# Attention kernel: early exponentials of one unit, global maximum on TensorE, reordered first two output units

## The diff under test

The exponentials of unit 0 are taken in the scores phase, during the last scores unit, with an interim maximum over all scores but those of the last unit (its negative, the bias, is `neg_early`). GpSimd makes that interim maximum global, within the scores phase. At the start of the output phase the final maximum goes over the partitions by TensorE: a product with the identity turns the column into a row, VectorE reduces the row, and a product with a row of minus ones gives the negated maximum to all partitions. Unit 0 stays scaled by the interim maximum; the small constant in its denominator is multiplied by exp(maximum - interim maximum), `rise`. Three constants (`sel_sum`, `part`, `eye`) are loaded in the scores phase. Units 0 and 1 multiply the first two tiles of 128 queries in pairs, tile of keys by tile of keys; the spreads and sums within them stand at other places, and the first group of four units is unrolled from the loop.

In the scores phase (ScalarE, VectorE and GpSimd):

```diff
+                    if last and u == UNITS - 1 and p >= NP // 2:
+                        early_exps(p - NP // 2)
+            def early_exps(i):
+                if i == 0:
+                    act.wait_ge(early_done, 1)
+                    act.wait_ge(s_masked, NU * NP)
+                e = s32[:, 0, :, :].rearrange("r (a b) t -> r a b t", a=2)[:, :, i:i + 1, :]
+                act.activation(e, e, ACT.Exp, bias=neg_early[:, 0:1])
...
+            def take_early_max(k):
+                dve.wait_ge(least_steps, 2 * B + 1)
+                dve.tensor_scalar(key_max[:, :], least[:, :], -1.0, MASKED, ALU.mult, ALU.add).then_inc(key_max_done, 1)
+                dve.wait_ge(key_max_done, 1)
+                dve.wait_ge(max_steps, k + 3)
+                dve.tensor_tensor(early_max[:, :], score_max[:, :], key_max[:, :], ALU.max).then_inc(early_local, 1)
...
+                    if last and u == UNITS - 1 and p == 0:
+                        take_early_max(n * NP)
+                    if last and u == UNITS - 1 and p == 3:
+                        dve.wait_ge(early_global, 1)
+                        dve.tensor_scalar(neg_early[:, :], key_max[:, :], -1.0, None, ALU.mult).then_inc(early_done, 1)
...
             raise_max(NU * NP, NP)
+            dve.wait_ge(max_steps, NU * NP + 3)
+            dve.tensor_tensor(score_max[:, :], score_max[:, :], early_max[:, :], ALU.max).then_inc(all_seen, 1)
+
+        @block.gpsimd
+        def _(pool):
+            pool.wait_ge(early_local, 1)
+            pool.partition_all_reduce(key_max[:, :], early_max[:, :], P, bass.bass_isa.ReduceOp.max)\
+                .then_inc(early_global, 1)
```

In the output phase, the orders of TensorE:

```diff
-        spread_at = {(0, 2): 0, (0, 5): 1, (1, 0): 2, (1, 3): 3, (1, 6): 4, (2, 1): 5, (2, 4): 6, (2, 7): 7}
-        sums_at = (1, 7)
+        def products(first, u):
+            if first and u < 2:
+                return [(t, p) for p in range(NP) for t in range(2)] + [(t, p) for t in range(2, TB) for p in range(NP)]
+            return [(t, p) for t in range(TB) for p in range(NP)]
+        def spread_at(first, u):
+            if first and u < 2:
+                return ({19: 0, 21: 1, 23: 2, 25: 3, 27: 4, 29: 5, 31: 6}, {14: 0, 16: 1, 18: 2, 20: 3, 23: 4, 25: 5, 28: 6, 31: 7})[u]
+            return {2: 0, 5: 1, 8: 2, 11: 3, 14: 4, 17: 5, 20: 6, 23: 7}
+        def sums_at(first, u):
+            return (30, 24)[u] if first and u < 2 else 15
...
-                for t in range(TB):
-                    pe.wait_ge(bo_filled, n * TB + t + 1)
-                    for p in range(NP):
+                for k, (t, p) in enumerate(products(first, u)):
+                    if p == 0:
+                        pe.wait_ge(bo_filled, n * TB + t + 1)
+                    if more and k in spread_at(first, u):
+                        spread(n + 1, 1 - s, spread_at(first, u)[k])
+                    if more2 and k == sums_at(first, u):
+                        sums(n + 2, s)
+                    if t == 0:
+                        pe.wait_ge(p_lo_done, n * NP + p + 1 + RBANKS)
+                        if first and u == 0 and p + RBANKS < NP:
+                            spread(0, 0, p + RBANKS)
+                        if first and u == 1 and p == 1:
+                            spread(n, s, NP - 1)
...
-            for o in ps_o:
-                mm = pe.matmul(o[:, :], sel_bc[:, 0, 0, :], sel_bc[:, 0:2, :, :].rearrange("r p t k -> r (p t k)"),
-                               start=True, stop=True)
-            mm.then_inc(o_written, 1)
-            pe.wait_ge(sum_in, 32)
+            pe.matmul(ps_bc[0][0:1, 0:P], score_max[:, 0:1], eye[:, :], start=True, stop=True).then_inc(max_turned, 1)
+            for o in ps_o[0:2]:
+                write_once(o)
+            pe.wait_ge(max_found, 1)
+            pe.matmul(ps_bc[0][:, P:P + 1], minus_ones[0:1, :], max_one[0:1, 0:1], start=True, stop=True)\
+              .then_inc(max_spread, 1)
             sums(0, 0)
-            for p in range(NP):
+            for o in ps_o[2:4]:
+                write_once(o)
+            for p in range(RBANKS):
                 spread(0, 0, p)
             sums(1, 1)
-            with pe.Fori(0, NG - 1) as g:
-                group(g, False)
-            group(NG - 1, True)
+            group(0, True, False)
+            with pe.Fori(1, NG - 1) as g:
+                group(g, False, False)
+            group(NG - 1, False, True)
```

ScalarE and VectorE at the start of the output phase, and the unit orders:

```diff
+            def quarter_exps(i):
+                e = s32[:, 1, :, :].rearrange("r (a b) t -> r a b t", a=2)[:, :, i:i + 1, :]
+                done = act.activation(e, e, ACT.Exp, bias=neg_max[:, 0:1])
+                if i % 2 == 1:
+                    done.then_inc(exp_done, 1)
+            act.sem_inc(exp_done, 2)
             act.wait_ge(max_done, 1)
-            exps(0, 0, 0)
-            exps(0, 0, 1)
-            exps(1, 1, 0)
-            exps(1, 1, 1)
+            act.activation(rise[:, :], neg_max[:, :], ACT.Exp, bias=neg_early[:, 0:1], scale=-1.0).then_inc(rise_done, 1)
+            quarter_exps(0)
+            quarter_exps(1)
+            act.wait_ge(bo_in, 16)
+            first_fill(0)
             r_first(0)
+            first_fill(1)
             r_second(0)
-            act.wait_ge(affine_in, 48)
-            act.wait_ge(o_written, 1)
-            for p in range(NP):
+            quarter_exps(2)
+            round_p(0, 0, 0)
+            quarter_exps(3)
+            round_p(0, 0, 1)
+            first_fill(2)
+            round_p(0, 0, 2)
+            first_fill(3)
+            for p in range(3, NP):
                 round_p(0, 0, p)
...
+                    invert_at, second_at = ((6, None), (5, 6))[u] if first and u < 2 else (3, 5)
...
-            dve.tensor_scalar(key_max[:, :], least[:, :], -1.0, MASKED, ALU.mult, ALU.add).then_inc(key_max_done, 1)
-            dve.wait_ge(key_max_done, 1)
-            dve.tensor_tensor(score_max[:, :], score_max[:, :], key_max[:, :], ALU.max).then_inc(max_local, 1)
-            dve.wait_ge(max_global, 1)
-            dve.tensor_scalar(neg_max[:, :], key_max[:, :], -1.0, None, ALU.mult).then_inc(max_done, 1)
-            dve.wait_ge(sum_in, 32)
-            invert(0)
+            dve.wait_ge(max_turned, 1)
+            dve.tensor_reduce(max_one[0:1, 0:1], ps_bc[0][0:1, 0:P], axis=AX.X, op=ALU.max).then_inc(max_found, 1)
+            dve.wait_ge(max_spread, 1)
+            dve.tensor_scalar(neg_max[:, :], ps_bc[0][:, P:P + 1], 1.0, None, ALU.mult).then_inc(max_done, 1)
+
+            dve.wait_ge(rise_done, 1)
+            dve.tensor_scalar(tiny_first[:, :], rise[:, :], TINY, None, ALU.mult).then_inc(tiny_done, 1)
+            dve.wait_ge(tiny_done, 1)
+            invert(0, tiny_first[:, 0:1])
```

More of the change, by code:

```diff
@@ L45, in build @@
 def build(nc, xT, x, ctxT, maskT, wk, wqT, wv, wo, bk, bq, bv, bo, gamma, beta,
-          sel_sum_d, sel_bc_d, part_d, out):
+          sel_sum_d, sel_bc_d, part_d, eye_d, out):
     scores_d = nc.dram_tensor("scores", (NU - UB, P, NP * TT), F32, kind="Internal").ap()
@@ L59, in build @@
         score_max, key_max, neg_max = sb("score_max", [P, 1]), sb("key_max", [P, 1]), sb("neg_max", [P, 1])
+        early_max, neg_early = sb("early_max", [P, 1]), sb("neg_early", [P, 1])
+        part = sb("part", [P, 2])
+        eye, minus_ones = sb("eye", [P, P]), sb("minus_ones", [1, P])
         scores_phase(nc, xT, ctxT, maskT, wk, wqT, wv, wo, bk, bq, bv, sel_bc_d, scores_d, u_d,
-                     s32, sel_bc, score_max, least)
-        output_phase(nc, x, scores_d, u_d, bo, gamma, beta, sel_sum_d, part_d, out,
-                     s32, sel_sum, sel_bc, score_max, least, key_max, neg_max)
+                     s32, sel_bc, score_max, least, key_max, early_max, neg_early,
+                     ((sel_sum[:, :, :], sel_sum_d), (part[:, :], part_d), (eye[:, :], eye_d)), minus_ones)
+        output_phase(nc, x, scores_d, u_d, bo, gamma, beta, out,
+                     s32, sel_sum, sel_bc, part, eye, minus_ones, score_max, neg_max, neg_early)
 def split_product(pe, out, lhs, rhs, first, last):
@@ L136, in scores_phase @@
 def scores_phase(nc, xT, ctxT, maskT, wk, wqT, wv, wo, bk, bq, bv, sel_bc_d, scores_d, u_d,
-                 s32, sel_bc, score_max, least):
+                 s32, sel_bc, score_max, least, key_max, early_max, neg_early, constants, minus_ones):
     with ExitStack() as ctx:
@@ L190, in scores_phase @@
         least_steps, max_steps = sem("least_steps"), sem("max_steps")
+        constants_in, key_max_done = sem("constants_in"), sem("key_max_done")
+        early_local, early_global, early_done = sem("early_local"), sem("early_global"), sem("early_done")
+        all_seen = sem("all_seen")
         s_stored = [sem(f"s_stored{i}") for i in range(2)]
@@ L310, in group @@
                         load_sel()
+                        for to, of in constants:
+                            sp.dma_start(to, of).then_inc(constants_in, 16)
                     if u == 1:
@@ L327, in _ @@
                 sp.wait_ge(u_stored[i], 32 * (2 * NG))
```

(133 more changed lines are left out.)

## The computation

```python
qh = (q @ Wq + bq).reshape(Bn, Tq, H, DK)
kh = (k @ Wk + bk).reshape(Bn, Tk, H, DK)
vh = (v @ Wv + bv).reshape(Bn, Tk, H, DK)
attn = jnp.einsum('bqhd,bkhd->hbqk', qh, kh)
attn = attn * mask[None]
attn = attn - jnp.max(attn)
attn = jnp.exp(attn) * mask[None]
attn = attn / (jnp.sum(attn, axis=-1, keepdims=True) + 1e-15)
out = jnp.einsum('hbqk,bkhd->bqhd', attn, vh).reshape(Bn, Tq, H * DK)
out = out @ Wo + bo
x = out + residual
# then mean, variance over the last axis, (x - mu) / sqrt(var + 1e-5) * gamma + beta
```

## Where the time went without the edit

| | before |
|---|---|
| time, median of 3 runs | 1731.3 us (1730.97 to 1731.58) |
| profiled execution: its own time / its span | 1729.62 us / 1727.8 us |
| TensorE busy | 1666.0 us, 96% of the span |
| VectorE busy | 1157.9 us, 67% |
| ScalarE busy | 945.0 us, 55% |
| GpSimd busy | 419.0 us, 24% |

### One profiled run, no edit

How to read it: one execution, slowest core, us unless ns; L and a number is a source line. 1 busy time by engine, 2 the same in 40 slices (tenths; PEclk the granted TensorE clock), 3 DMA queues, 4 the chain that set the end, 5 groups by cost and what they waited for, 6 DMA issues and landing times. The chain is left out here.

```text
span 1727.8 us, 31110 instructions
## 1 busy us (share of the span) xinstructions
PE 1666.0 (96%) x11011; PEld 848.1 (49%) x11012; DVE 1157.9 (67%) x2362; ACT 945.0 (55%) x1417; POOL 419.0 (24%) x519
## 2 busy tenths in 40 slices
PE   4999999999999999999995999999999999999997
PEld 4435556465464654645542444444444444444443
DVE  7665555665556655566545887878787877887774
ACT  7755555555545555455544555555564556555542
POOL 0000000000000000000000555555555555555556
PEclk8999999999999999999997999999999999999999
DMA  7455354452644526445236456655655456555621
GB/s 232 147 200 172 119 211 161 161 188 103 225 147 175 188 84 243 140 172 193 74 146 223 159 199 243 231 215 193 234 223 190 190 221 243 218 209 204 243 107 65
DMA packets 81469, 315.01 MB, mean 182 GB/s; under 512 B 5392, under 2 KB 9616, under 8 KB 71696
## 3 DMA queue, kind: packets, MB, share of 16 engines
q1 hardware_dynamic: 81424, 314.41, 49.7%
HBM read 184.37 MB, written 130.02 MB: 182 GB/s over the span
## 5 line engine op out<-in xcount | busy, mean ns | idle before, releaser
L70 PE MATMUL ps_s<-x_hi,g_hi 128*128 128x512 f16 x1024 | 389.7, 381 | 7.5 <-ACT s L509 7.4
L72 PE MATMUL ps_s<-x_hi,g_lo 128*128 128x512 f16 x1024 | 389.3, 380 | 0.0
L71 PE MATMUL ps_s<-x_lo,g_hi 128*128 128x512 f16 x1024 | 389.3, 380 | 0.0
L79 PE MATMUL ps_o<-u,p_hi 128*128 128x512 f16 x1024 | 388.4, 379 | 0.0
L80 PE MATMUL ps_o<-u,p_hi 128*128 128x512 f16 x1024 | 388.1, 379 | 0.0
L81 PE MATMUL ps_o<-u,p_lo 128*128 128x512 f16 x1024 | 388.1, 379 | 0.0
L509 ACT ACTIVATE s<-ps_s,c_bias 128x512 f32<-128x512 f32 x256 | 176.0, 688 | 309.5 <-PE ps_s L72 306.3
L631 DVE TENSOR_TENSOR score_max<-score_max,tile_max 128x1 f32<-128x1 f32 x257 | 40.8, 159 | 315.6 <-ACT s L509 313.8
L898 ACT ACTIVATE p_hi<-ps_bc 128x512 f16<-128x512 f32 x256 | 149.4, 593 | 176.9 <-DVE ps_bc L988 174.9
L1079 POOL PARTITION_ALL_REDUCE key_max<-score_max x1 | 0.4, 377 | 917.0 <-issue 917.0
L1099 POOL TENSOR_TENSOR y<-y,gamma_b 128x512 f32<-128x512 f32 x128 | 162.8, 1272 | 192.6 <-ACT y L908 192.6
(11 more groups left out here) (87 smaller groups left out, 2367.9 us busy)
## 6 DMA issues: line engine op xcount, KB each, us to landing
scores<-s SPq DMA_DIRECT2D x30, 2048.0 KB, 7.6
s<-scores SPq DMA_DIRECT2D x30, 2048.0 KB, 7.8
x<-xT_in SPq DMA_DIRECT2D x32, 1024.0 KB, 9.5
u_halves<-u_out SPq DMA_DIRECT2D x64, 512.0 KB, 3.0
u<-u_halves SPq DMA_DIRECT2D x16, 2048.0 KB, 11.8
y<-x_in SPq DMA_DIRECT2D x32, 1024.0 KB, 10.2
out<-y SPq DMA_DIRECT2D x31, 1024.0 KB, 4.2
mask<-maskT_in SPq DMA_DIRECT2D x32, 256.0 KB, 10.4
```

Source lines behind the costliest of these rows:

```text
L70: pe.matmul(out, lhs_hi, rhs_hi, start=first, stop=False)
L71: pe.matmul(out, lhs_hi, rhs_lo, start=False, stop=False)
L72: return pe.matmul(out, lhs_lo, rhs_hi, start=False, stop=last)
L79: pe.matmul(out, lhs_hi, rhs_hi, start=False, stop=False, skip_group_check=True)
```

## Expected

TensorE was taken to bound the kernel except at the seam, where a serial chain holds it. Unbroken start 14.2 us sooner, less 0.4 us for a longer scores end, gave 1717.5 us, range 1713.5 to 1722.5.

## On the chip

The edit hardly moved the run time (-0.46%).

| | before | after |
|---|---|---|
| time, median | 1731.1 us (6 runs) | 1722.8 us (1721.1 to 1724.4, 6 runs) |
| ratio to before | | 0.9954, 95% interval 0.9944 to 0.9965 |
| profiled execution: its own time / its span | 1729.6 / 1727.8 us | 1722.6 / 1720.8 us |

The change is worth 8.3 us by the medians and 7.0 us by the two profiled spans; the profiled execution of the kernel before is 1.5 us faster than its median. I had forecast 13.8 us off a median of 1731.3 us, to 1717.5 us, and the range ended at 1722.5: the direction was right, the size was not.

What follows compares the result with a forecast made beforehand.

Steps and rivals of the forecast that it cites:

- The early exponentials cause no stall in the scores phase: Last scores unit: scores come every 2.6 us, against about 1 us per quarter of exponentials, so no stall was expected.
- The 0.4 us that I took off for a longer end: End of the scores block: it was to become longer, taking 0.4 us off the 14.2 us won.
- First spread at 919.6, unit 1's sums done at 924.3: Seam: first spread at 919.6 instead of 928.20; spreads 0 to 2 and unit 1's sums to end near 924.3.
- Products start at half speed, 1.3 us: Unit 0's first products: granted clock 0.50 from 915, rising only after 935, was to cost 1.3 us.
- TensorE sets the pace through the pairs, instead of waiting for all eight tiles: First products: each pair worth 1.3 us against 1.2 us of VectorE per tile, so TensorE would set the pace.
- the 14.2 us by which the unbroken start: Start of the output phase: TensorE's unbroken start was to move from 942.4 to 928.2, 14.2 us won.
- Stalls on unit 1's late reciprocals and tiles, 1.5 us: Unit 1: TensorE was to wait 1.5 us, as VectorE is over 70% busy in this phase.
- My strongest way to the other side: Unit 0: clock stays at 0.50 throughout, 23 us more than counted, time about 1740 us; chance of slower 0.05.

## Looking back

### Why the forecast had the direction and missed the size

The main cause of the measured gain is the seam between the phases. Taking unit 0's exponentials beside the last scores unit, and the maximum over the partitions by two small TensorE steps, brings the first spread (TensorE's first laying of unit 0's reciprocals over the partitions) from 928.20 to 920.38 us. With this part alone the kernel took 1724.0 us, with the whole change 1722.8 us, against about 1731. The paired orders of units 0 and 1 alone, on the old seam, took 1733.0 us. How the 7 us of the seam divide between the exponentials and the maximum was not tried.

- *The early exponentials cause no stall in the scores phase.* Right. GpSimd's reduction for the interim maximum began at 892.2 us and VectorE took its answer at 899.4 us without a wait; from the last scores product to TensorE's first work of the next phase it takes 2.76 us, 2.80 before. The 0.4 us that I took off for a longer end was not needed.
- *First spread at 919.6, unit 1's sums done at 924.3.* Nearly right: 920.38 and 925.4. The sums ran at half clock for part of the time, and a quarter of the exponentials takes 1.14 us, not 1.
- *Products start at half speed, 1.3 us*, since the granted clock before was 0.50 from 915 to 935 us. Wrong, in the kernel's favour: the clock rose as TensorE ended unit 1's sums (granted 0.50 from 920 to 925, 0.93 from 925 to 930), and the first products at 925.75 stand 0.21 us apart.
- *TensorE sets the pace through the pairs, instead of waiting for all eight tiles.* Right for unit 0: no gap between 925.4 and 964.8 us. But I counted the idle time that this avoids as won, and it came back behind it. Of the 14.2 us by which the unbroken start (from where TensorE has no gap) was to come sooner, the first spread was to give 8.6 and the new orders 5.6; the whole change is faster than the seam alone by 1.2 us, which the runs do not resolve.
- *Stalls on unit 1's late reciprocals and tiles, 1.5 us.* This is the step that failed. Unit 1's cost nothing; TensorE sat idle for 1.3 us on a tile of unit 2 and 5.7 us on unit 3's reciprocal, 7.0 us in all, and lost 1.5 us more at half clock: 8.5 us instead of 1.5. With the start 1.1 us later and the 1.3 us of half speed not needed, the forecast's unbroken start of 928.2 comes to 928.2 + 7.0 + 1.1 - 1.3 = 935.0 us, that is 7.4 us before the old 942.4, and the spans differ by 7.0 us.

Why that term was so large: I followed TensorE through units 0 and 1 and took VectorE's busy share, over 70%, for slack. But the pairs do not make VectorE's tiles come sooner. With the seam changed alone, VectorE's first tile of unit 1 was at 937.4 us, with the pairs added at 939.3. From the first spread to 1000 us TensorE was idle 6.5 us with the seam alone, in the first 20 us, and 7.0 us with the pairs, all of it behind 950 us. With the pairs on the old seam the same two stalls stood there, 1.3 and 5.7 us: they come with the paired orders.

In the changed kernel the debt can be counted. TensorE's unbroken start moved from 942.4 to 925.4, 17 us, while VectorE's first tile of unit 1 moved from 944.2 to 939.3, 4.8 us. So VectorE had to do units 1 and 2 with 12 us less lead, and it could not make that up: it walks from the first tile of unit 1 to the first of unit 2 in 24.6 us (939.3 to 963.9), while TensorE's own period is 24.4 us. In those 24.6 us it waits for GpSimd, 1.2 and 2.8 us, because the small inverse deviation of a block stands behind two passes of 1.26 us over the block before. Between 940 and 1000 us these waits are 7.9 us with the pairs and 3.1 us with the usual orders, on the same seam. The Trainium skill, "PSUM — Partial Sum Buffer", section "Engine vs sequencer instructions", says that the queues of ScalarE, VectorE and GpSimd are strict FIFO. The trace agrees for VectorE: the spread for unit 2's first tile was begun on TensorE at 960.12, but VectorE started the tile at 963.92, right behind the shift that had waited 2.8 us, and not in the wait.

That VectorE was behind with all its work, and not with one item, is shown. With unit 3's reciprocal alone taken early, the wait for it vanished and 6.1 us of waits for tiles took its place (1722.8 us, no change). With GpSimd's order alone rewritten (the inverse deviation of a block taken before the two passes over the block before it, in all units), TensorE's idle fell only to 4.6 us, and a tail longer by 1.35 us and a longer dip of the clock ate most of it (1723.3 us). With both, and GpSimd's new order only in the first four units so that the tail was as before, idle fell to 3.6 us, the clock stayed up, and the time fell to 1718.0 us. From the last scores product to the end that is 4.7 us less than in the changed kernel, where the two singly give 0.4 us (1.75 without the longer tail) and 0.6 us: the two causes are in series, and each hid part of what the other gave. The last 3.6 us are settled only in part: with the row statistics cut to an eighth of the columns in the first four units, so that part of the work is left out, idle fell to 2.6 us, so load is about 1 us of it. The time was 1716.9 us, a difference that the runs do not resolve. What holds the other 2.6 us stays open.

My strongest way to the other side, a clock that stays at half speed through unit 0, did not happen there. It came in small at 984 us, behind the stall that I had sized too low, and cost 1.5 us.

### What to carry to other kernels

When a start-up is reordered so that the bounding engine gets its work sooner, write down for each engine that feeds it how much sooner its own first item of the next unit comes; the difference of the two shifts is owed, and it is paid back as stalls unless the feeder's whole cycle, its in-order waits included, is shorter than the bounding engine's. A busy share near 80% with waits that a third engine sets was no slack here. If one repair of a stall changes nothing, look at whether the wait has a new name, and at the end of the kernel for what the repair itself costs, before calling the repair useless; two causes in series show only when both are taken away.

### What the runs showed of the hardware

- A maximum over 128 partitions costs little on TensorE and VectorE: from the first product at 911.34 to the negated maximum in all partitions at 913.03 it takes 1.7 us, where VectorE waited 5.7 us (with the paired orders on the old seam 6.8 us) for GpSimd's reduction. How much of that wait is the reduction itself is not shown: GpSimd's row is 0.38 us long, and 5.27 us pass before it for which the trace shows no cause. In the changed kernel the reduction of the interim maximum, for which GpSimd had been waiting since the start of the scores phase, began 0.14 us after its operand was written (892.06 to 892.20), with a row of 0.71 us. What the 5.27 us are stays open, and whether they could be avoided with the reduction left on GpSimd was not tried.
- TensorE's granted clock fell to 0.50, the 1.2 GHz level, in the course of an idle of 5.7 us, and, with unit 3's reciprocal taken early, by the end of an idle of 2.6 us; idles of 1.3 and 1.9 us left it at 2.4 GHz. The length of an idle alone does not tell: before the change the clock was 1.00 at the end of an idle of 2.9 us (to 943.74), and at the seam the same idle of 2.39 us ended at full clock in the changed kernel (first product 0.38 us) and at half (0.58 us) in the two kernels that take unit 3's reciprocal early or have GpSimd's order rewritten, whose seam is the same code. The Trainium skill, "TensorE: Matmul & The Clock Gate", Part 1, has two levels, 1.2 GHz when idle and 2.4 GHz when busy; the products here agree, 0.43 us apart at the one and 0.215 us at the other.
